# Whole tiles by zero padding, one product for low, B and C, state sums in four column groups, scores in four row groups, and a new beat table

### What is the reference?

```python
# scan block, on layernorm(x)
x_in = x @ w_in
dt_low, Bm, Cm = split(x_in @ w_x, [64, 80])            # 64 + 16 + 16 columns
dt = softplus(dt_low @ w_dt + b_dt) * (DT_MAX - DT_MIN) + DT_MIN
def step(h, inp):                                       # over time; h is (b, 256, 16)
    dA = dtt[:, :, None] * A
    h = exp(dA) * h + einsum('bdn,bn,bd->bn', dA, bt, ut)[:, None, :]
    return h, einsum('bdn,bn->bd', h, ct) + Dp * ut
# feed-forward block: 256 -> 704 -> 256
h = silu(fp4(x) @ fp4(w_gate).T) * (fp4(x) @ fp4(w_up).T)
y = fp4(h) @ fp4(w_down).T
# attention block: 16 heads of 16, q and k through elu(x) + 1
kv += k[:, None] * v[None, :];  ksum += k;  y = (q @ kv) / (q @ ksum + eps)
# whole
x = x + scan(norm(x)); x = x + ffn(norm(x)); x = x + attn(norm(x)); x = x + ffn(norm(x))
```

### What was edited?

- h gets 768 columns, of which the last 64 are zero; w_dn, w_x and w_dt get zero rows or columns up to 128. The products and turns of L952, L959 and L877 then work on whole 128 by 128 tiles.
- One product of u with the padded w_x gives low, B and C in 128 rows; B and C are then spread over the partitions by one product each with a matrix of zeros and ones (before, each was a product of its own from u, over two halves).
- State sums are issued for two states (four half-states) at a time, in four column groups, and slots are freed in that step.
- Score products are issued for four row groups in turn, into four banks, in one step; the turn of k is a step of its own.
- The epsilon of P's norm is added on GpSimd, not on VectorE.
- Nearly every entry of TIMES is new (a few are shown), and R2 of the last batch starts one beat earlier.

```diff
-N_SETUP_POOL = 26
+N_SETUP_POOL = 34
-PARTS_AT = {..., "G": (32, 2, 16), ...}
+PARTS_AT = {..., "G": (32, 4, 8), ...}
-LAST_AT = {"R1": (66, 3), "R2": (94.7, 3.5)}
+LAST_AT = {"R1": (66, 3), "R2": (93.7, 3.5)}
 TIMES = {
...
-        ("G", "sum"): 2.451, ("Y", "turn"): 0.353, ("R1", "turn_x"): 5.529, ("R1", "up0"): 6.639,
+        ("G", "sum"): 3.634, ("Y", "turn"): -0.688, ("R1", "turn_x"): 5.363, ("R1", "up0"): 6.264,
...
-                  "S0": ("a_s0", "act", "a_s0"), "S1": ("a_s0", "act", "a_s0"), "S2": ("a_s1", "act", "a_s1"),
-                  "S3": ("a_s1", "act", "a_s1"), ...
+                  "S0": ("a_s0", "act", "a_s0"), "S1": ("a_s0", "act", "a_s0"), "S2": ("a_s0", "act", "a_s1"),
+                  "S3": ("a_s0", "act", "a_s1"), ...
...
-        w_x = sb("w_x", [P, DH, RANK + 2 * NS])
-        w_dt = sb("w_dt", [RANK, D])
+        w_x = sb("w_x", [P, DH, P])
+        w_dt = sb("w_dt", [P, D])
...
-                self.x, self.h = two("x", [P, D]), two("h", [P, F])
+                self.x, self.h_wide = two("x", [P, D]), two("h", [P, FK * P])
+                self.h = [wide[:, 0:F] for wide in self.h_wide]
...
-                    sp.wait_ge(summed, b * NS + k - SLOTS + 1)
+                    sp.wait_ge(summed, (b * NS + k - SLOTS) // DH + 1)
...
+            for f in (f1, f2):
+                for wide in f.h_wide:
+                    setup(pool.memset(wide[:, F:FK * P], 0.0))
+            pool.wait_ge(s_set[0], done[0])
+            setup(pool.memset(w_dn[F - (FK - 1) * P:P, FK - 1, :], 0.0))
...
-                    nc.scalar.activation(hqT[:, 3 * P:5 * P], src[:, 0:2 * P], ACT.Copy)
-                    rest = F - 5 * P
-                    nc.scalar.activation(hqT[0:rest, 5 * P:6 * P], src[0:rest, 2 * P:3 * P], ACT.Copy).then_inc(done, 1)
+                    copy_out(f, b, t, "hqT1", hqT[:, 3 * P:6 * P], 3 * P)
...
+                elif step == "low":
                     to, done = take("P", b, 0, step, ["u0", "u1"])
                     for k in range(DH):
-                        last = nc.tensor.matmul(to[0:n, :], w[:, k, :], u[par][:, k, :],
+                        last = nc.tensor.matmul(to[:, :], w_x[:, k, :], u[par][:, k, :],
                                                 start=(k == 0), stop=(k == DH - 1))
+                elif step == "B":
+                    to, done = take("P", b, 0, step, ["low"])
+                    last = nc.tensor.matmul(to[:, :], sel_bc[:, 0, :], low[:, :], start=True, stop=True)
...
-                for k in range(DH):
-                    last = nc.tensor.matmul(c_rep[:, :], w_xC[:, k, :], u[par][:, k, :],
-                                            start=(k == 0), stop=(k == DH - 1))
-                last.then_inc(c_ready, 1)
+                nc.tensor.matmul(c_rep[:, :], sel_bc[:, 1, :], low[:, :], start=True, stop=True).then_inc(c_ready, 1)
...
-            def sum_states(b, n):
-                pe.wait_ge(read_out, upto(b, NS, n, DH))
...
-                for h in range(DH):
-                    j, q = divmod(rows_of(DH * n + h)[1], 4)
-                    last = nc.tensor.matmul(acc_y[32 * j:32 * j + 32, :], sel_y[:, q, :], bar[slot][:, h, :],
+            def sum_states(b, g):
+                pe.wait_ge(read_out, upto(b, NS // DH, g, 2 * DH))
...
+                for m in range(2 * DH * g, 2 * DH * (g + 1)):
+                    slot, _ = slot_of(b, m // DH)
+                    j, q = divmod(rows_of(m)[1], 4)
+                    last = nc.tensor.matmul(acc_y[32 * j:32 * j + 32, :], sel_y[:, q, :], bar[slot][:, m % DH, :],
...
-                            n = min(P, F - lo)
-                            last = nc.tensor.transpose(to[0:n, k * P:(k + 1) * P], f.h[r][:, lo:lo + n],
+                            last = nc.tensor.transpose(to[:, k * P:(k + 1) * P], f.h_wide[r][:, lo:lo + P],
...
-                        last = nc.tensor.matmul(to[:, 0:D], f.hqT[0:n, k, :], w_dn[0:n, k, :],
+                        last = nc.tensor.matmul(to[:, 0:D], f.hqT[:, k, :], w_dn[:, k, :],
...
-                elif s in ("a_s0", "a_s1"):
+                elif s == "a_s0":
                     pe.wait_ge(qk_ready, upto(b, TILES, t))
-                    pair = range(2 * int(s[-1]), 2 * int(s[-1]) + 2)
-                    taken = [take("R1", b, t, f"S{g}") for g in pair]
+                    taken = [take("R1", b, t, f"S{g}") for g in range(4)]
                     for grp in range(DH):
                         for odd in range(2):
                             at = (2 * grp + odd) * P
-                            for g, (to, filled) in zip(pair, taken):
+                            for g, (to, filled) in enumerate(taken):
                                 rows = slice(2 * HD * g, 2 * HD * (g + 1))
                                 last = nc.tensor.matmul(to[:, at:at + P], fqk[r][rows, 1, grp, :],
                                                         q_par[r][rows, odd, grp, :], start=True, stop=True)
```

More of the change, by code:

```diff
@@ L35 @@
 HALVES = NS * DH
-N_SETUP_POOL = 26
-PARTS_AT = {"P": (0, 0, 1), "M": (32, 1, 32), "D": (32, 2, 16), "G": (32, 2, 16), "S": (48.95, 16, 2), "Y": (65.0, 1, 2), "R1": (66, 3, 4), "R2": (95.7, 7, 4)}
-LAST_AT = {"R1": (66, 3), "R2": (94.7, 3.5)}
+N_SETUP_POOL = 34
+PARTS_AT = {"P": (0, 0, 1), "M": (32, 1, 32), "D": (32, 2, 16), "G": (32, 4, 8), "S": (48.95, 16, 2), "Y": (65.0, 1, 2), "R1": (66, 3, 4), "R2": (95.7, 7, 4)}
+LAST_AT = {"R1": (66, 3), "R2": (93.7, 3.5)}
 TIMES = {
     "sp": {
-        ("P", "load"): -3.406, ("P", "keep0"): 14.981, ("P", "keep1"): 27.058, ("D", "spread"): -15.115,
-        ("R2", "down"): 9.437,
+        ("P", "load"): -0.497, ("P", "keep0"): 20.63, ("P", "keep1"): 27.582, ("D", "spread"): -9.609,
+        ("R2", "down"): 18.594,
     },
     "pe": {
[7 rows of a table removed]
[7 rows of a table added]
     },
     "act": {
[13 rows of a table removed]
[13 rows of a table added]
     },
     "dve": {
[14 rows of a table removed]
[14 rows of a table added]
     },
     "pool": {
[5 rows of a table removed]
[5 rows of a table added]
     },
@@ L106 @@
 ATTENTION_USES = {"xT": ("a_turn", "act", "a_turn"), "qk": ("a_qkv", "dve", "a_qkv"), "v": ("a_qkv", "act", "a_v"),
-                  "S0": ("a_s0", "act", "a_s0"), "S1": ("a_s0", "act", "a_s0"), "S2": ("a_s1", "act", "a_s1"),
-                  "S3": ("a_s1", "act", "a_s1"), "kT": ("a_s1", "act", "a_s1"), "num": ("a_sum", "act", "a_sum"),
+                  "S0": ("a_s0", "act", "a_s0"), "S1": ("a_s0", "act", "a_s0"), "S2": ("a_s0", "act", "a_s1"),
+                  "S3": ("a_s0", "act", "a_s1"), "kT": ("a_s1", "act", "a_s1"), "num": ("a_sum", "act", "a_sum"),
                   "kv": ("a_sum", "dve", "a_sum"), "numt": ("a_flip", "dve", "a_flip"),
@@ L225, in build @@
         a_rep = sb("a_rep", [P, DH, P])
-        w_xB, w_xC = sb("w_xB", [P, DH, P]), sb("w_xC", [P, DH, P])
+        sel_bc = sb("sel_bc", [P, 2, P])
         sel_y = sb("sel_y", [P, 4, 32])
@@ L244, in build @@
         u = [sb(f"u{i}", [P, DH, T]) for i in range(2)]
-        dt_low = sb("dt_low", [RANK, T])
+        low = sb("low", [P, T])
         sp_pos = [sb(f"sp_pos{h}", [P, T]) for h in range(DH)]
@@ L402, in _ @@
                 (w_in[:, :, :], w_in_d.rearrange("(k p) e -> p k e", p=P)),
-                (w_x[:, :, :], w_x_d.rearrange("(k p) e -> p k e", p=P)),
-                (w_dt[:, :], w_dt_d),
+                (w_x[:, :, 0:RANK + 2 * NS], w_x_d.rearrange("(k p) e -> p k e", p=P)),
+                (w_dt[0:RANK, :], w_dt_d),
                 (b_dt[:, :], b_dt_d.rearrange("(h p) -> p h", p=P)),
@@ L498, in _ @@
             setup(pool.memset(sel_y[:, :, :], 0.0))
+            for f in (f1, f2):
[3 more added lines that the diff above has]
+            setup(pool.memset(w_dn[F - (FK - 1) * P:P, FK - 1, :], 0.0))
+            pool.wait_ge(s_set[0], done[0])
+            pool.wait_ge(s_set[0], done[0])
+            setup(pool.memset(w_dt[RANK:P, :], 0.0))
+            pool.wait_ge(s_set[0], done[0])
+            for k in range(DH):
+                setup(pool.memset(w_x[:, k, RANK + 2 * NS:P], 0.0))
             setup(pool.memset(rows_e[:, :, :], math.e))
@@ L578, in part_p @@
                 if s == "rstd":
+                    pool.wait_ge(p_mv_ready, upto(b, 1, 0))
+                    pool.tensor_tensor(p_var[:, :], p_mv[:, :, 1], eps_col[:, :].broadcast_to([P, TILES]), ALU.add)\
+                        .then_inc(p_var_ready, 1)
+                    pool.tensor_tensor(p_below[:, :], p_mv[:, :, 0], minus_one[:, :].broadcast_to([P, TILES]), ALU.mult)
                     pool.wait_ge(p_var_ready, upto(b, 1, 0))
-                    pool.tensor_tensor(p_below[:, :], p_mv[:, :, 0], minus_one[:, :].broadcast_to([P, TILES]), ALU.mult)
                     pool.tensor_tensor(p_rstd[:, :], p_var[:, :], minus_half[:, :], ALU.pow).then_inc(p_rstd_ready, 1)
@@ L661, in part_p @@
                 elif step == "low":
-                    evac(step, dt_low[:, :], RANK)
+                    evac(step, low[:, :])
```

(65 more changed lines are left out.)

### What did one profiled run look like?

The page is one execution under the profiler, slowest core; times in us unless marked ns, Lnnn a source line. Parts: engine busy times, 40 slices in busy tenths (PEclk is TensorE's granted clock), DMA queues, the critical chain, the costliest instruction groups (busy, mean ns, idle before and its releaser), DMA issues.

```text
span 2690.8 us, 40656 instructions
## 1 busy us (share of the span) xinstructions
PE 2374.1 (88%) x12908; PEld 1374.2 (51%) x12908; DVE 2220.2 (83%) x4120; ACT 1822.3 (68%) x3677; POOL 1010.1 (38%) x1632
## 2 busy tenths in 40 slices
PE   2559799998989999898999989899998989979897
PEld 1115456464645646464564646456464545646574
DVE  6887888979888897988889798887979888797744
ACT  4667767685776768576676867767686776756342
POOL 3013343434434343443434344343434434343533
PEclk8669999999999999998999999999999999999998
DMA  3432312212131222313122131312213131221000
GB/s 78 113 103 56 87 43 67 74 53 80 42 92 43 67 75 51 81 42 92 42 64 74 51 87 42 93 42 64 73 52 87 42 87 48 63 71 29 5 5 10
DMA packets 104433, 165.96 MB, mean 62 GB/s; under 512 B 15442, under 2 KB 34078, under 8 KB 104222
## 3 DMA queue, kind: packets, MB, share of 16 engines
q1 hardware_dynamic: 104222, 163.37, 22.3%
HBM read 146.55 MB, written 16.78 MB: 61 GB/s over the span
## 4 chain that ended last, share of the span: by engine, by line
PE 57%; DVE 28%; ACT 6%; issue 5%; POOL 2%; DMA 1%; SPq 0%; DVEq 0%; POOLq 0%; ACTq 0%
PE bank L959 13%; PE bank L942 10%; DVE scan_bufs L1248 8%; PE acc_y L907 6%; PE bank L980 4%; DVE scan_bufs L1258 4%; PE bank L939 4%; PE bank L998 4%; PE bank L952 3%; PE bank L986 2%; PE bank L872 2%; DVE f_h_lean L1100 2%; PE bank L1026 1%; PE bank L877 1%; DVE f_h_max L1132 1%
## 5 line engine op out<-in xcount | busy, mean ns | idle before, releaser
L1248 DVE TENSOR_TENSOR_SCAN scan_bufs<-scan_bufs,inp_bank 128x512 f32<-128x512 f32 x512 | 620.2, 1211 | 17.5 <-ACT scan_bufs L639 17.4
L942 PE MATMUL bank<-w_gu,f_xqT 128*128 128x512 f32 x1024 | 494.6, 628 | 5.4 <-ACT f_xqT L700 5.4
L959 PE MATMUL bank<-w_dn,f_hqT 128*128 128x256 f32 (+1 forms) x1536 | 393.3, 399 | 7.2 <-ACT f_hqT L749 7.2
L907 PE MATMUL acc_y<-scan_bufs,sel_y 128*32 128x512 f32 x1024 | 294.8, 659 | 100.8 <-DVE scan_bufs L1258 99.4
L632 ACT ACTIVATE scan_bufs<-scan_bufs,a_rows 128x512 f32<-128x512 f32 x512 | 366.3, 715 | 4.6 <-DMA scan_bufs<-dt_copy 4.6
L572 POOL TENSOR_SCALAR_AFFINE_SELECT masked_scores<-masked_scores 128x512 f32<-128x512 f32 x256 | 176.0, 711 | 462.9 <-ACT masked_scores L700 462.9
L1258 DVE TENSOR_TENSOR scan_bufs<-scan_bufs,c_bank 128x512 f32<-128x512 f32 x512 | 342.9, 670 | 2.0 <-PE c_bank L893 0.3
L959 PEld LDWEIGHTS bank<-w_dn,f_hqT 128*128 128x128 f32 (+1 forms) x1536 | 277.7, 193 | 129.7 <-issue 84.8
L942 PEld LDWEIGHTS bank<-w_gu,f_xqT 128*128 128x128 f32 x1024 | 196.1, 201 | 265.0 <-issue 263.9
L554 POOL TENSOR_TENSOR f_h<-f_h,f_h_inv 128x704 f32<-128x704 f32 x128 | 191.0, 1492 | 360.6 <-DVE f_h_inv L1143 360.6
L639 ACT ACTIVATE scan_bufs<-scan_bufs 128x512 f32<-128x512 f32 x512 | 319.5, 624 | 0.0
(11 more groups left out here) (203 smaller groups left out, 4580.6 us busy)
## 6 DMA issues: line engine op xcount, KB each, us to landing
scan_bufs<-dt_copy SPq DMA_DIRECT2D x512, 256.0 KB, 3.6
xp<-L_attn_a_x SPq DMA_DIRECT2D x16, 512.0 KB, 4.7
dt_copy<-dt SPq DMA_DIRECT2D x32, 256.0 KB, 2.9
out<-x SPq DMA_DIRECT2D x64, 128.0 KB, 3.1
w_attn<-L_attn_b_W_attn SPq DMA_DIRECT2D x1, 768.0 KB
scan_bufs<-L_ffn_w_gate SPq DMA_DIRECT2D x1, 704.0 KB
scan_bufs<-L_ffn_w_up SPq DMA_DIRECT2D x1, 704.0 KB
masked_scores<-L_ffn_w_down SPq DMA_DIRECT2D x1, 704.0 KB
```

The lines of the kernel that those rows point to most:

```text
L907: last = nc.tensor.matmul(acc_y[32 * j:32 * j + 32, :], sel_y[:, q, :], bar[slot][:, h, :], start=(q == 0), stop=(q == 3), tile_position=( ...
L942: last = nc.tensor.matmul(to[:, :], f.xqT[:, k, :], w_gu[:, k, g, lo:hi], start=(k == 0), stop=(k == DH - 1))
L959: last = nc.tensor.matmul(to[:, 0:D], f.hqT[0:n, k, :], w_dn[0:n, k, :], start=(k == 0), stop=(k == FK - 1))
L1248: nc.vector.tensor_tensor_scan(half, half, inp[:, :], 0.0, ALU.mult, ALU.add)\
```

### How fast was the old version?

| | |
|---|---|
| time, median of 3 (range) | 2687.83 us (2686.1 to 2688.37) |
| profiled execution, own time | 2692.52 us |
| its span | 2690.8 us |
| PE busy | 2374.1 us (88%) |
| DVE busy | 2220.2 us (83%) |
| ACT busy | 1822.3 us (68%) |
| POOL busy | 1010.1 us (38%) |
| granted TensorE clock, mean | 0.947 |
| chain that ended last, shares | PE 57%, DVE 28%, ACT 6%, issue 5% |
| state sums, L907, 1024 records of PE | 294.8 us busy |
| scores, L998, 2048 records of PE | 138.5 us busy |
| whole turns of h, L952, 640 records | 97.6 us busy |
| dt products, L877, 64 records of 64x512 | 36.8 us busy |
| B product, L872, 64 records | 30.3 us busy |
| DVE idle ahead of L1299, for ACT's tanh | 156.0 us |
| DVE idle ahead of L1276, for PE's down product | 96.9 us |

### Did it help?

Change in run time: -8.6%.

| | before | after |
|---|---|---|
| time, median | 2687.66 us | 2456.17 us (2453.19 to 2458.8) |
| ratio, with its 95% interval | | 0.9139 [0.9123, 0.9155] |
| span of the profiled execution | 2690.8 us | 2457.1 us |
| PE busy | 2374.1 us | 2094.8 us (279.3 less) |
| DVE busy | 2220.2 us | 2122.1 us (98.1 less) |

The kernel is 231.5 us faster, 8.6%.

A forecast was written before the change was run, and what follows sets the result against it. TensorE was taken to set the pace before and VectorE, at about 2217 us, to be the limit after. Steady work 135 us less and the end some 10 us gave about 2540 us, 8 times in 10 within 2470 to 2620.

The forecast's parts named there:

- TensorE as the limit before: Steady stretch of the kernel before: TensorE, busy 277.5 of 300 us, sets the pace, with VectorE close behind at 256.3.
- What leaves TensorE: State sums, scores, padding, B and C: together about 297 us less, PE from 2374 to about 2077 us.
- The term for the dt products: Padding of L877 to whole tiles: some 6 us less on TensorE, by the ratio of 64 rows to 128.
- VectorE loses nearly nothing and keeps about 2217 us: VectorE's busy time over the whole kernel: hardly changed by the change, about 2217 us.
- VectorE as the limit after: Kernel after: VectorE, at about 2217 us, becomes the limit, and most of TensorE's saving turns into PE idle.
- The share that VectorE reaches: Steady stretch: VectorE's busy share rises from 0.854 to about 0.91, so 2200 us become 2065, 135 us less.
- The end of the kernel: The PE-heavy end of the kernel: gives some 10 us.
- The way to slower: Scores holding four of five banks, scan slots held for two states: 320 us more PE standstill, about 2710 us; slower 0.06.

### Why was the prediction too cautious?

**The main cause of the outcome.** TensorE set the pace, and the change took 279 us of busy time from it; but that work turned into time only where the order let it. The new order on the old operations gave 42.5 us (2643.2 us). The changed operations, with the scores left in two row groups, gave nothing under the old order (2686.0 us), 73 us when only the DMA queue's five beats, its own entries of the table, were new (2612.6 us), and 207 us under the whole new order (2478.6 us). With four row groups as well it is 231.5 us (2456.2 us). Given the new order, the operations are worth 187 us (2643.2 to 2456.2). Of these the state sums in four column groups are 79.6 us and the scores in four row groups 22.4 us, each by putting it back alone. The 85 us that are left belong, by subtraction, to the padding with the merged ScalarE copies, the single product for low, B and C, and the moved epsilon; these were not tried alone.

**TensorE as the limit before.** Right. TensorE was busy 277.5 of 300 us, and with the old operations it stayed the limit, at 279.6 us, even under the new order.

**What leaves TensorE.** Right in kind and nearly in size: 297 us were forecast and 279.3 measured. Sums 147 forecast, 132.5 measured; scores 69 and 63.3; padding of the down product 27 and 39.4; padding of the turns 16 and 19.7; dt products 6 and 3.9; B and C 32 and 28.4. The six terms sum to 287.2 us; the other products rose by some 8 us in sum. The term for the dt products was said to go by the ratio of the durations over 64 and 128 rows, 0.350 and 0.245 us; that ratio gives 11 us of 36.8, and the difference of 0.105 us for each of 64 records gives 7.

**"VectorE loses nearly nothing and keeps about 2217 us."** This is the step that failed. VectorE's busy time fell by 98.1 us, to 2122.1. Its instructions were fewer by only 18 of 4120, but many were shorter: in the old order many with two SBUF operands, and small ones that scale by a constant, began while GpSimd was at work, and stood until it ended. The old order put on the old and on the changed operations leaves VectorE at 2216 to 2220 us, the new order on either at 2122 to 2132 us, so the order alone does it. The Trainium skill, page "SBUF — State Buffer", section "SBUF: two separate sides", says that VectorE and GpSimd share a pair of ports and that whoever takes it first holds it for a whole instruction. The trace agrees: a 128x16 instruction of 0.15 us took 1.03 us and ended within 0.03 us of GpSimd's end. An added GpSimd product made 16 instructions of 0.40 us last over 1 us.

**VectorE as the limit after, "most of the saving turns into PE idle".** This failed with it. TensorE's idle time rose from 316.7 to 362.3 us, by 45.6 us of the 279.3; the forecast's own numbers let it rise by 149 of 297. TensorE still set much of the pace: with the sums alone put back it was busy 103.3 us more and the kernel took 79.6 us more, with the scores alone put back 51.0 and 22.4 us. VectorE alone as the limit would have taken up most of that in TensorE's idle time.

**The share that VectorE reaches.** 0.91 was forecast for the steady part and 0.914 measured (274.21 of 300 us; 0.909 over the stretch from 500 to 2100 us). The 0.91 was set without a working, so that it came so near is luck in part. The forecast of idle time held with it: about 145 us less was implied (148 us of time and 3 us of work), and 135.6 us measured, as the waits for tanh and the down product shrank from 156.0 and 96.9 us to 38.2 and 43.5. The span fell by 233.7 us, and that is 98.1 us of VectorE busy and 135.6 us of VectorE idle. By the forecast's own arithmetic, 95 us of work at a share of 0.914 are 104 us, and 2540 less 104 is 2436 us, with 2456 measured: the missed term is large enough for the whole miss. That it made up the miss is arithmetic and not shown: with the old operations the new order took 88 us off VectorE's busy time too, and gave 42.5 us.

**The end of the kernel.** About 10 us were forecast. VectorE's last product for the scans' input starts at 2346.26 us before and at 2125.88 us after, so the part behind it went from 344.5 to 331.2 us, 13 us.

**The way to slower.** Four banks at once and slots held for two states did not cost what was feared under the new order: TensorE stood 25.5 us, 0.9 us at the most, for a bank that ScalarE had yet to empty of scores. Under the old order the held slots did bite, at a place not thought of: the DMA queue stood behind a slot load with the next x behind it, and VectorE waited 74.8 us for x. With only the DMA queue's beats changed that wait was gone and the time fell by 73.4 us.

**What stays open.** Of the 134.9 us between the old and the new order of the compute engines (changed operations, DMA queue new in both), 93.7 us stand as VectorE busy and 41.2 us as VectorE idle; how much the time would fall if VectorE's holds went and nothing else changed was not measured.

### What carries over to other kernels?

Work taken from the busiest engine of a hand-ordered kernel may give nothing until the order follows: here 186 us less on TensorE gave 0 us under the old order, and 73 us once the DMA queue's five beats were new. Before taking the second engine's busy time as a floor, look at the spread of one instruction's duration. Here the same 128x704 instruction took from 0.86 to 1.95 us; part of "busy" was waiting, and another order freed it. When a buffer is released in larger groups, look at what stands behind its reload in the same DMA queue.

### What did the runs show of the hardware?

- Holds between VectorE and GpSimd are counted as busy on both. GpSimd's scaling of h took 1.39 us by itself, and 1.90 us when it began 0.16 us behind a VectorE instruction with two SBUF operands; its busy time was 1010.1 us under the old order and 941.6 us under the new one with the same operations. VectorE's reads of the states, whose second operand is a PSUM bank, were not longer under either order (670 and 672 ns on average), though 149 of 512 began while GpSimd was at work under the old one.
- Four column groups of 32 take 1.81 times less than two for the sums (294.5 us with the sums alone put back, 162.3), and four row groups 1.99 times less for the scores (149.3 us with the scores alone put back, 75.2). The Trainium skill, page "TensorEngine Tiling (Array Packing)", section "Theoretical Speedup", gives up to 2 times for a dimension of at most 64 and up to 4 times for one of at most 32. An estimate from these two is up to 2 times from two groups to four, and the runs come close.
- A product over 64 rows, the last of a chain whose others are over 128, cost TensorE more than those: 0.350 against 0.245 us a record. Zeros in the other 64 rows made all 1536 records 0.237 us.
- The mean granted clock of the stretch from 1000 to 1300 us, between the two levels of 1.2 and 2.4 GHz, was 0.94 of full speed where TensorE was busy 253.9 of 300 us (old order, changed operations), 0.96 with 261.1 us (only the DMA queue's beats new) and 0.97 with 268.3 us (the kernel after). It did not follow the busy time alone: the kernel before had 0.96 with 277.5 us. TensorE's busy time for the same operations was 2187.6 us in the first of these and 2145.8 us under the new order; how much of that is the clock was not separated.
